# A graph network's node stage: one of four normalizations moves from ScalarE to GpSimd, and VectorE's order changes

**Profile.** One profiled execution on the slowest core, in us unless ns is written; L12 is line 12 of the kernel. 1 busy time (PEld: TensorE's weight loads), 2 busy tenths in 40 slices (PEclk: granted clock), 3 DMA queues, 4 the chain that ended last, 5 costly groups with the idle time before them and its releaser, 6 DMA issues.

```text
span 1416.4 us, 22538 instructions
## 1 busy us (share of the span) xinstructions
PE 1115.0 (79%) x6096; PEld 714.9 (50%) x6096; DVE 1164.3 (82%) x3369; ACT 744.4 (53%) x1669; POOL 947.0 (67%) x999
## 2 busy tenths in 40 slices
PE   3777777775877748788778778887669999999986
PEld 1444444443665535455445445554346666666653
DVE  4699899997986847877777878887509999999999
ACT  1222222222655524444444434443259999999986
POOL 7777777777777757777777777777447555555540
PEclk9799999998999979999999989999779999999998
DMA  7556566564776657777787778777568877777541
GB/s 160 160 152 166 154 160 163 163 175 109 231 212 188 184 143 206 237 223 236 219 237 232 224 203 245 227 231 215 165 199 234 241 221 220 220 218 217 178 146 65
DMA packets 228096, 275.49 MB, mean 194 GB/s; under 512 B 95551, under 2 KB 168519, under 8 KB 227972
## 3 DMA queue, kind: packets, MB, share of 16 engines
q1 hardware_dynamic: 146602, 113.44, 27.2%
q0 software_dynamic: 38176, 77.02, 24.8%
q10 hardware_dynamic: 43194, 83.59, 15.8%
HBM read 171.09 MB, written 102.82 MB: 193 GB/s over the span
## 4 chain that ended last, share of the span: by engine, by line
DVE 24%; POOL 13%; DMA 9%; issue 8%; PE 7%; ACT 1%; ACTq 0%; SPq 0%; POOLq 0%; DVEq 0%
POOL item_b L765 13%; DMA item_b<-near,index_b 6%; DVE c L1085 5%; DVE result L1138 4%; DVE stats L1108 4%; DVE y L1102 4%; DVE c L1092 3%; PE messages_b L792 2%; DVE mean_var L1116 2%; PE picked L207 2%; PE pre_b L782 2%; PE pre_b L778 1%; PE rows_tb L800 1%; DMA patch<-both,patch_from 1%; DMA feat_b<-src_side 1%
## 5 line engine op out<-in xcount | busy, mean ns | idle before, releaser
L398 POOL DMA_INDIRECT item<-in_x,src_all x392 | 382.1, 975 | 121.8 <-issue 118.5
L765 POOL DMA_INDIRECT item_b<-near,index_b x392 | 370.6, 945 | 131.1 <-issue 108.5
L1006 POOL DMA_INDIRECT item_n<-both,pair_first x196 | 186.8, 953 | 148.3 <-ACT item_n L1180 101.3
L226 DVE TENSOR_TENSOR_SCAN messages_b<-bars,messages_b 96x512 f32<-96x512 bf16 x98 | 125.8, 1284 | 97.6 <-PE messages_b L792 96.2
L226 DVE TENSOR_TENSOR_SCAN messages<-bars,messages 96x512 f32<-96x512 bf16 x98 | 125.9, 1285 | 72.9 <-issue 47.4
L207 PE MATMUL picked<-high,src_hot 128*128 128x196 bf16 x784 | 165.7, 262 | 12.8 <-DVE unused L215 12.7
L207 PE MATMUL picked<-low,src_hot 128*128 128x196 bf16 x784 | 164.2, 261 | 0.0
L913 ACT ACTIVATE lower_b<-pre_b,bias_low 96x512 f32<-96x512 f32 x98 | 66.9, 682 | 179.2 <-PE pre_b L782 177.7
L455 PE MATMUL hist<-cols_hot,rows_hot 125*128 125x392 bf16 x400 | 106.7, 396 | 58.3 <-DVE cols_hot L545 58.3
L1180 ACT ACTIVATE item_n<-item_n,filled 128x192 f32<-128x192 f32 x392 | 144.7, 440 | 10.7 <-DMA item_n<-both,pair_first 10.7
L215 DVE SCALAR_TENSOR_TENSOR unused<-iota,src_col,picked 128x196 bf16<-128x196 int16 x392 | 143.4, 401 | 0.0
(11 more groups left out here) (141 smaller groups left out, 2229.5 us busy)
## 6 DMA issues: line engine op xcount, KB each, us to landing
both<-rows_both ACTq DMA_DIRECT2D x97, 384.0 KB
src_side<-feat ACTq DMA_DIRECT2D x97, 256.0 KB, 2.6
feat_b<-src_side SPq DMA_DIRECT2D x97, 256.0 KB, 4.5
near<-rows_both ACTq DMA_DIRECT2D x97, 192.0 KB
rows_both<-near SPq DMA_DIRECT2D x97, 192.0 KB, 3.7
xs<-in_x SPq DMA_DIRECT2D x97, 192.0 KB, 3.6
out<-result SPq DMA_DIRECT2D x97, 192.0 KB, 3.4
src_row<-src_rows SPq DMA_DIRECT2D x98, 128.0 KB
```

Of the source, the lines that this page charges most:

```text
L226: return nc.vector.tensor_tensor_scan(found, bars[:, bass.ds(g.start, g.width)], found, first, ALU.add, ALU.max)
L398: p.indirect_dma_start(item[g.slot][0:g.parts, u, 0:D], None, x[:, :], bass.IndirectOffsetOnAxis(ap=src_all[0:g.parts, g.index * U + u:g.i ...
L765: nc.gpsimd.indirect_dma_start(item[g.slot][0:g.parts, u, :], None, near[:, :], bass.IndirectOffsetOnAxis(ap=index[g.slot][0:g.parts, u:u ...
L1006: nc.gpsimd.indirect_dma_start(item[g.index % ITEMS][0:g.parts, 2 * h:2 * h + 2, :].rearrange("p u d -> p (u d)"), None, both[:, :], bass. ...
```

**Timings so far.**

| | before |
|---|---|
| median of three runs | 1418.21 us (1416.85 to 1418.58) |
| profiled execution | 1418.56 us, its span 1416.4 us |
| VectorE busy over the span | 82% |
| TensorE busy over the span | 79% |
| GpSimd busy over the span | 67% |
| ScalarE busy over the span | 53% |
| node stage, first group's work to the end | about 1060 to 1416 us |

**Computes.**

```python
def _egnn_conv(x, src, dst, edge_attr, W_msg, W_edge, W_root, b):
    msg = x[src] @ W_msg + edge_attr @ W_edge
    agg = jax.ops.segment_max(msg, dst, num_segments=x.shape[0])
    agg = jnp.where(jnp.isneginf(agg), 0.0, agg)
    return agg + x @ W_root + b
c1 = jax.nn.leaky_relu(_egnn_conv(X, src, dst, edge_attr, W1_msg, W1_edge, W1_root, b1))
c2 = jax.nn.leaky_relu(_egnn_conv(c1, src, dst, edge_attr, W2_msg, W2_edge, W2_root, b2))
...
x = _layernorm(x + c2)   # (x - mean) / sqrt(var + 1e-5) over the 96 features
```

**Change tried.** GpSimd normalizes node 3 with mean and reciprocal, as VectorE does for the others; it does so for group g - 9 after it has issued the gathers of group g. ScalarE's normalization and VectorE's shift are gone. On VectorE the statistics now stand ahead of the reciprocal.

```diff
+POOL_AFTER = 9
...
 @block.gpsimd, in body(g), behind the two gathers:
+                    if g.back(POOL_AFTER):
+                        normalize_right(g.back(POOL_AFTER))
+
+                def normalize_right(g):
+
+                    pool.wait_ge(rstd_ready, g.index + 1)
+                    if g.back(RING):
+                        pool.wait_ge(result_stored[g.index % RING], g.index // RING * 16)
+                    for u in range(LEFT, U):
+                        last = nc.gpsimd.tensor_scalar(
+                            result[g.index % RING][0:g.parts, u, :], y[g.index % RING][0:g.parts, u, :],
+                            mean_var[g.index % RING][0:g.parts, u, 0:1], rstd[g.index % RING][0:g.parts, u:u + 1],
+                            ALU.subtract, ALU.mult)
+                    last.then_inc(right_ready, 1)
...
                 each_group(body)
+                for j in range(GROUPS - POOL_AFTER, GROUPS):
+                    normalize_right(Group(j))
...
 @block.vector:
-                def shift_means(g):
...
                     if middle:
                         lower(middle)
                         add_x(middle)
+                        take_stats(middle)
                     if old:
                         invert(old)
-                    if middle:
-                        take_stats(middle)
-                    if old:
-                        shift_means(old)
                         normalize_left(old)
                     if new:
                         leak1(new)
...
 @block.scalar:
-                def normalize_right(g):
...
                     bias(g)
-                    if g.back(4):
-                        normalize_right(g.back(4))
```

More of the change, by code:

```diff
@@ L953, in build_gnn @@
             std = [sb(f"std{n}", [P, U]) for n in range(2)]
-            shift = [sb(f"shift{n}", [P, 1]) for n in range(RING)]
             rstd = [sb(f"rstd{n}", [P, U]) for n in range(RING)]
@@ L968, in build_gnn @@
             std_ready, rstd_ready = sem("std_ready"), sem("rstd_ready")
-            shift_ready = sem("shift_ready")
             left_ready, right_ready = sem("left_ready"), sem("right_ready")
@@ L1245, in _ @@
                 root(Group(GROUPS - 3))
-                normalize_right(Group(GROUPS - 4))
                 scale(Group(GROUPS - 1))
                 root(Group(GROUPS - 2))
-                normalize_right(Group(GROUPS - 3))
                 root(Group(GROUPS - 1))
-                normalize_right(Group(GROUPS - 2))
-                normalize_right(Group(GROUPS - 1))
 _INS = ["x", "src", "dst", "edge_attr_32", "L0_gnn_W1_msg", "L0_gnn_W1_edge", "L0_gnn_W1_root", "L0_gnn_b1",
```

**Forecast.** The prediction took VectorE's queue to bound each of the 98 node-stage groups: 0.59 + 0.66 + 0.20 = 1.45 us instead of 1.31, 13.7 us more in all. 1418.2 + 13.7 was rounded down to 1431 us, range 1413 to 1446.

**Effect.** The edit cost 1.5% of the run time.

The changed kernel takes 1438.36 us (median of four runs, 1437.14 to 1440.31) against 1417.53 us before (1415.67 to 1418.58): ratio 1.015, 95% interval 1.0136 to 1.0163. It is 20.8 us slower; the two profiled executions, 1437.14 and 1418.56 us, are 18.6 us apart.

What follows compares the result with a forecast made beforehand.

Steps and rivals of the forecast that it cites:

- The main cause: Node stage, VectorE's queue: statistics ahead of the reciprocal lengthen addition to normalization from 1.31 to 1.45 us per group.
- ScalarE loses a normalization that VectorE doesn't wait for, so this buys nothing: Node stage: only VectorE's queue sets a group's cost, so ScalarE's removed normalization gains nothing.
- 0.06 us, for the shift: Node stage, VectorE: dropping the shift saves the queue only 0.06 us a group.
- net 0.14 us: Node stage, each group: addition to normalization 1.45 us instead of 1.31 us; times 98 groups, 13.7 us more.
- The 0.20: Node stage, VectorE: the normalization now waits for the reciprocal just in front, 0.17 plus 0.03, 0.20 us a group.
- The feared cost: Node stage: GpSimd's operation stops VectorE 0.3 us in each group, 29 us more, near 1460 us; chance 1 in 10.
- 0.29 us from GpSimd's 128x128 selections: Node stage, GpSimd: its 128x96 normalization takes a time similar to 0.29 us and fits into its free half.

**Why the prediction was right, and where it was not.**

**The main cause was named and is shown.** The prediction said that the new order makes VectorE's queue longer: with the reciprocal right in front of the normalization that needs it, and the statistics right behind the addition, addition to normalization would go from 1.31 to 1.45 us. It went to 1.45 us. With the old order alone put back into the changed kernel, the time fell from 1438.4 to 1414.6 us; with the new order alone in the kernel before, it rose from 1417.1 to 1432.7 us. The order is worth 24 us in the one and 16 us in the other, and it alone turns a small gain (1414.6 against 1417.1 us) into a loss. It is worth less in the kernel before because ScalarE held every other group there (below): the new order took a group from 3.62 us on average to 3.75 us, and from 3.53 us near the end.

The mechanism is the neighbour. In the kernel before, the reciprocal started 0.08 us before the addition had ended, and the statistics 0.06 us before the reciprocal had: neither needed the other's result. An instruction that waits for its neighbour's result starts 0.03 to 0.04 us after its end instead. The leak, VectorE's first instruction for a group, follows the normalization of an earlier group; from leak to leak is the time of a group. The old order had no dependent pair between the addition and the leak, since the reciprocal stood between addition and statistics, and the statistics between reciprocal and normalization. The new one has two. The Trainium skill, page "VectorE: DVE Perf Modes", section "The DRAIN you can't avoid", says that "A next op that is not held starts earlier", and the overlaps of 0.06 to 0.08 us agree. In the same section of the Trainium skill eight copies took as long with a semaphore after each as with one after the last. Here the instruction behind also needs its neighbour's result, and by the starts above that costs about 0.1 us against an independent neighbour.

**"ScalarE loses a normalization that VectorE doesn't wait for, so this buys nothing": this step failed.** VectorE was busy for 99% of a stretch of the node stage in the kernel before, and still ScalarE held it. The kernel before, the leaks of three groups, ScalarE's work between them, and the product that ScalarE's first scaling (`c<-pre`) reads:

```profile
1249.80 0.61 PE L1060 MATMUL pre<-root,c 97*128 97x96 f32 x4
...
1251.70 0.46 ACT L1220 ACTIVATE result<-y,shift,rstd 128x96 f32<-128x96 f32 x1
...
1252.02 0.74 DVE L1085 SCALAR_TENSOR_TENSOR c<-pre,bias,biased 96x512 f32<-96x512 f32 x1
...
1252.06 0.58 ACT L1189 ACTIVATE x_cols<-x_t 96x512 f32<-96x512 f32 x1
...
1252.54 0.47 ACT L1203 ACTIVATE c<-pre 128x384 f32<-128x384 f32 x1
...
1255.73 0.74 DVE L1085 SCALAR_TENSOR_TENSOR c<-pre,bias,biased 96x512 f32<-96x512 f32 x1
...
1256.06 0.47 ACT L1203 ACTIVATE c<-pre 128x384 f32<-128x384 f32 x1
...
1256.67 0.52 DVE L1092 SCALAR_TENSOR_TENSOR c<-pre,c 128x384 f32<-128x384 f32 x1
...
1256.78 0.30 ACT L1210 ACTIVATE std<-mean_var,eps 128x4 f32<-128x4 f32 x1 [0.24 <-DVE mean_var L1116]
...
1259.26 0.74 DVE L1085 SCALAR_TENSOR_TENSOR c<-pre,bias,biased 96x512 f32<-96x512 f32 x1
```

The groups alternate: 3.71 us, then 3.53 us. In the first, ScalarE's scaling ends at 1253.01 and VectorE's next instruction, which needs it, starts at 1253.04, 1.02 us after the leak. In the second the scaling ends at 1256.53, well ahead, and the same distance is 0.94 us. No idle time shows, because the overlap that was lost is not idle time. The first scaling was late in ScalarE's own queue: TensorE's product for it was done at 1250.41, but ScalarE's normalization and its copy of x, one right behind the other, ran until 1252.64. The alternation ended at about 1343 us, when ScalarE's copies of x ran out (and TensorE's transposes for them), and from there every group took 3.53 us. With ScalarE's normalization gone and the old order kept, every group past the start-up took 3.46 us. So the move itself was worth about 0.16 us a group up to there (3.62, the mean of 3.71 and 3.53, less 3.46). Of this the forecast had 0.06 us, for the shift, the small VectorE instruction that served only ScalarE's normalization; the 0.07 us from 3.53 to 3.46 agrees with it. The forecast counted the other 0.10 us, ScalarE's hold, as nothing: some 8 us over 80 groups. Why three normalizations on VectorE also took 0.86 us in the slow groups and 0.80 to 0.81 us in the others is not shown.

**The order itself was priced a little low.** The forecast's net 0.14 us was 0.20 us for the order less 0.06 us for the shift. With the old order put back, the group went from 3.70 to 3.46 us: 0.24 us. The 0.20 was right; the rest lies behind the start of the normalization, which took 0.88 us instead of 0.79. In the slower one GpSimd's operation starts 0.06 us after VectorE's, in the faster one 0.17 us after. The changed kernel's own trace has groups with and without the overlap: in five from 1088 to 1104 us, where GpSimd's operation doesn't fall beside VectorE's normalizations, these took 0.81 us. With the new order and no normalization on GpSimd at all they took 0.81 us too. But the overlap is not enough by itself, as 0.79 us at an offset of 0.17 us shows; so that the two engines hinder each other, and at which offsets, is made likely and not shown by a run of its own. The Trainium skill, page "SBUF — State Buffer", section "SBUF: two separate sides", has GpSimd share a pair of ports with a VectorE operation that runs in a two-port mode or has two inputs in SBUF, under an exclusive lock, so that the later operation waits for the whole of the earlier. No row shows in which mode VectorE's normalization runs; a wait of VectorE for all of GpSimd's 0.75 us is not in this trace's steady groups, where its normalizations took at most some 0.09 us longer.

**A term was missing: GpSimd's drain at the end.** The prediction looked for no cost at the end of the kernel. In the kernel before, GpSimd's last operation ended 43 us before the end; now GpSimd does the last normalization, and the 8.7 us drain that closes its queue begins with it and ends 6 us past the last store. With node 3 of the last three groups on VectorE instead, the time fell by 5.8 us.

So it is partly luck that the forecast of 1431 us came as near as it did to 1438: its errors offset each other. Between the first and the last leak of the profiled executions the forecast was 13.7 us more, and 10.5 us came, the order's cost less a gain from ScalarE that had been set to nothing; the drain then added 6 us, and 2.4 us came from ahead of the stage, which the change doesn't touch.

**The feared cost, VectorE at a standstill for 0.3 us a group behind GpSimd, did not come.** It had a chance of 1 in 10 and would have led to 1460 us, outside the forecast's own range of 1413 to 1446 us. With GpSimd's operation in it and the old order, the group is the shortest of all, 3.46 us. The length of that operation was misjudged: the forecast took 0.29 us from GpSimd's 128x128 selections, and it was 0.75 us, which still fitted into GpSimd's free time.

**What to carry to other kernels.**

In an in-order queue that is full, put an independent instruction between each producer and its consumer; a small one that seems to be in the way may be filling the gap that a dependent pair leaves. Here moving one left two dependent pairs, at about 0.1 us each, in every group. A full engine can still be held by another one: compare the period of its groups over the stage, and where it alternates or changes, look for the wait that ends last. Before an engine is given the last work of a kernel, look at how long its closing drain takes, and let that engine end early.

**What the runs showed of the hardware.**

GpSimd's drain took 8.7 us from its start in all four kernels with the node stage's normalization on GpSimd, whether the last three groups were its own or not, and 9.9 to 10.0 us in the two without; it ended some 8 us behind GpSimd's last operation each time. Where GpSimd is done early, this is hidden; where its work is the last, it is not.

GpSimd's issue of a gather took 0.95 us in the kernel before, and 1.33 us in the changed one where it overlapped VectorE's statistics (1253.97 to 1255.30 over 1254.52 to 1255.26). GpSimd's normalization took 0.75 us on average, and 1.10 us at 1086.99 and 1090.58, where it overlapped the statistics. Neither delayed a group here; that the statistics are the cause is not shown.

The edge stages, which the change doesn't touch, were slower in the profiled execution of each kernel in which GpSimd had arithmetic in the node stage. The gathers of the first stage, before and after (least/median/most ns):

```profile
L398 POOL DMA_INDIRECT item<-in_x,src_all x392: 925/944/3011, 5.0 to 506.3; - x196
```

```profile
L399 POOL DMA_INDIRECT item<-in_x,src_all x392: 929/952/2085, 5.1 to 509.7; - x196
```

The median was 952 ns in all four kernels with it and 944 or 945 ns in the two without, and the first leak of the node stage came at 1058.0 to 1061.6 us against 1056.4 and 1057.3 us. So 0.7 to 5.2 us of a difference between two profiles can arise ahead of the changed stage. That is one profile of each kernel, and the times of one kernel lie up to 5.6 us apart, so the later leak may be chance; why the median differs is open.
